# Routing ranks accumulated on TensorE, slot numbers in twelve VectorE operations, and a reordered step behind the experts

## The chip, the cores and the metric

The kernel runs on one core of a Trainium2 chip. The metric is the device time of one execution in microseconds, lower is better. All times below come from one execution recorded by the profiler, unless they are called a median of runs.

## The reference

The input x is 2048 tokens by 1024 features, float32. Two layers are added to it one after the other.

```python
# layer 0: quantise x, route each token to 2 of 8 experts
q = L0_cond(x)                        # 8 thresholds pick one of 8 step sizes, round, clip, scale back
logits = q @ gate_w                   # (2048, 8)
topv, topi = top_k(logits, 2); w = softmax(topv)
x = x + sum_k w[k] * (q @ expert_w[topi[k]])          # expert_w: (8, 1024, 1024)
# layer 1: linear with a low-rank adapter per batch row, then a gated linear
y = L1_cond(x)                        # x @ weight.T + bias + scale * adapter
dots = softmax(y @ centroids.T / 0.1) # 64 clusters
hits = dots > 0.01
query_sel = any(hits, axis=1); row_sel = any(hits, axis=0)[assignments]
x = x + where(query_sel[:, None] & row_sel[None, :], y @ w2.T + b2, 0)
```

## The kernel before, in words

Tokens are handled in 16 tiles of 128 (`NT`), in 8 pairs. There are five instruction streams (SyncE and GpSimd start the loads and stores, TensorE multiplies, VectorE and ScalarE do the rest), each written out by hand, and semaphores alone tie them together. Nothing reorders the work: each engine takes its own list in order.

**Stage 1, quantisation** (to about 320 us). VectorE and ScalarE quantise a pair of tiles at a time (`quantise`, `quotients`). TensorE transposes the quantised rows (`turn_q`, L1341), computes the gate logits (`gating`), and folds the two weight matrices of layer 1 into one (`product`), which goes to DRAM as `m_dram`.

**Stage 2, routing** (about 320 to 350 us). `choose` (L971 to L987) finds the two experts of each token and writes the one-hot sum `hotC`, first for 14 tiles, then for the last two. TensorE multiplies `hotC` once with a triangle (`tri`, ranks inside a tile, into `psl`) and once with `ones` (counts per tile, into `psg`). VectorE copies the counts and sums them over the tiles by a doubling scan (`scan`, L996), then over the experts by a second one, in tiles of 128 slots, and so gets a slot for each (token, choice): L1006 to L1029, nearly all of it a chain in which each operation waits for the one ahead. Each slot is split into tile and place by integer shifts and masks. From these come one-hots `hotB` (place, 128 x 32 per partition), `hotA` (tile) and `hotX` (tile times token number). 32 small products of `hotX` and `hotB` (`placed`) give `toku`, the token of each slot (L1055). VectorE computes the tables of the expert stage (`mt_need`, `mt_par`, `used`, `fills`, `freeat`, L1040 to L1053) while they run. GpSimd then gathers the first rows (L561).

**Stage 3, experts** (about 350 to 784 us). The rows sorted by expert form tiles of 128 slots; 36 of them are used here. For each tile TensorE transposes the gathered rows (`turn_rows`, L1396), ScalarE takes the high part, VectorE (tiles 0 and 1, `lower_first`) or GpSimd (later tiles, `rest`, L568) the low part, and TensorE does three products per 128 features and half row, 48 matmuls a tile (`multiply`, L1247, the line of the helper `mm`). A tile's accumulator is `main[:, b]`. VectorE makes each expert's high and low weights in `wslots` from a ring of four staged chunks (`lower`, L1068, and the copy at L1103), two experts at a time in two slots; chunk by chunk TensorE waits for `exp_lo`. Its order at the start is: the 8 chunks of expert 0 (`lower_first(0)` after four), then the 8 chunks of expert 1, with `lower_first(1)` after the second, then experts 2 and on. Before tile 0's products the transposes of both tiles 0 and 1 stand in TensorE's list.

**Stage 4, the step behind the experts** (784 to 820 us). When expert 6 is done, SyncE loads the folded matrix from `m_dram` in 8 chunks, two outstanding at a time (L458). ScalarE copies the high parts (L843), VectorE takes the low ones (`merged`, L1114), six ahead of the first sum and two behind it. GpSimd gathers the two expert rows of each token once every `y_dram` row is stored (L605). VectorE adds them (`total`, L1133, L1137), TensorE transposes the result (`turn_x1`, L1450), ScalarE and VectorE split it (`high`, L816; `low`, L1142). The order on VectorE is `total(0)`, the last two `merged`, `total(1)`, `low(0)`, `low(1)`. Both transposes use the same accumulator `pst`, so that of tile 1 waits for `low(0)`, and the first product of layer 1 stands behind both.

**Stage 5, layer 1** (820 us to the end). A loop over pairs (`pair` on TensorE and ScalarE, `whole` on VectorE) runs product, low-rank heads and scores, softmax test, and the store of each tile. After the last pair come, in order: the last tile's sum (L1158, L1164), the count of hit clusters, `cselb`, two products with `pickT`, a minimum over the row choice (L1226), and `flag` (L1227). If the flag is 1, as here, nothing more is done; all engines read it.

## Time and profile before

| | us |
|---|---|
| median of 3 runs | 1047.31 |
| the runs | 1045.05, 1049.88, 1047.31 |
| the profiled execution, its own time | 1045.7 |
| its span in the profile | 1043.9 |
| TensorE matmul busy | 898.3 |
| VectorE busy | 589.9 |
| ScalarE busy | 468.2 |
| GpSimd busy | 213.9 |

The span runs from the first to the last recorded instruction; 1.8 us of the execution's own time lie outside it. Busy time is a sum over stages that have different limits, so the stages are read one by one: the chain of waits (followed back from the last instruction) says which engine each stretch hangs on, the timeline what every engine does in it, and the granted clock of TensorE whether it runs at 2.4 GHz (1.00) or 1.2 GHz (0.50). "Idle" in brackets is the time in which an engine did nothing ahead of an instruction, and what ended it.

### The profile page before, as it was taken

Reading aid. Unit: us, or ns where it says so; the run is one execution under the profiler, and the core shown is the slowest. Engines: PE = TensorE matmul, PEld = TensorE weight load, DVE = VectorE, ACT = ScalarE, POOL = GpSimd, SP = SyncE. Lnnn points to the kernel's source line nnn. Section 1 sums busy time; section 2 is a strip of 40 time slices with the busy share of each in tenths; the row PEclk is TensorE's granted clock in tenths of the full one; section 3 lists DMA queues with packets and bytes.
Section 4 is the critical chain, followed back from the end, with each engine's and each line's share of the span. In section 5 each row is a group of like instructions: output and inputs, shape, how many; then the busy total and the mean of one; then the engine's idle time right before and its main releaser. Section 6 shows DMA issues by size and latency. Waiting matters only on the chain.

```text
span 1043.9 us, 13186 instructions
## 1 busy us (share of the span) xinstructions
PE 898.3 (86%) x4141; PEld 692.1 (66%) x4142; DVE 589.9 (57%) x582; ACT 468.2 (45%) x427; POOL 213.9 (20%) x196
## 2 busy tenths in 40 slices
PE   2687499399364698999999999999992999999997
PEld 2454355255243586888888888888881888887785
DVE  7999999999998899490000006000006454455543
ACT  6998989999885221222222222222215212212220
POOL 3000101011000233343322233322302221122200
PEclk9988799799686699999999999999995999999999
DMA  8413524122148368584222224422237344444410
GB/s 240 145 42 143 190 84 154 67 111 108 42 161 295 129 246 300 192 327 163 80 100 81 100 80 161 149 80 101 81 125 245 103 149 149 169 169 169 157 60 40
DMA packets 50504, 148.43 MB, mean 142 GB/s; under 512 B 15600, under 2 KB 15600, under 8 KB 50288
## 3 DMA queue, kind: packets, MB, share of 16 engines
q1 hardware_dynamic: 32480, 82.73, 22.7%
q0 software_dynamic: 12384, 45.98, 12.7%
q10 hardware_dynamic: 5616, 19.41, 4.6%
q8 instruction: 14, 0.23, 0.1%
q14 instruction: 10, 0.08, 0.0%
HBM read 106.32 MB, written 45.45 MB: 145 GB/s over the span
## 4 chain that ended last, share of the span: by engine, by line
PE 60%; DVE 26%; issue 6%; ACT 5%; DMA 2%; DVEq 1%; POOL 0%; ACTq 0%; POOLq 0%
PE main L1247 52%; DVE qrow L941 11%; DVE buckets L922 5%; PE pst L1396 3%; PE psg L1247 2%; DVE mask L917 2%; DVE qrow L932 2%; DVE wslots L1103 1%; PE pst L1450 1%; DVE wslots L1068 1%; ACT buckets L706 1%; ACT buckets L701 1%; DVE yout L922 1%; DVE gring L922 1%; DMA par<-n_L_cond_scaling_factors 1%
## 5 line engine op out<-in xcount | busy, mean ns | idle before, releaser
L1247 PE MATMUL main<-wslots,split 128*128 (+1 forms) x2496 | 590.1, 395 | 3.6 <-DVE wslots L1068 3.6
L1247 PEld LDWEIGHTS main<-wslots,split 128*128 128x128 f32 x2496 | 466.9, 189 | 103.1 <-issue 7.3
L777 ACT COPY yout<-main 128x1024 f32<-128x1024 f32 x36 | 36.5, 1013 | 300.1 <-PE main L1247 300.1
L1103 DVE CAST wslots<-stage 128x1024 fp32r<-128x1024 f32 x48 | 44.8, 933 | 179.2 <-PE main L1247 177.6
L1247 PE MATMUL main<-raw,stage 128*128 128x512 f32 x288 | 135.6, 627 | 11.8 <-DVE qrow L941 10.2
L568 POOL TENSOR_TENSOR split<-gring,split 128x1024 fp32r<-128x1024 f32 x34 | 86.0, 2529 | 253.1 <-ACT gring L771 253.1
L1247 PEld LDWEIGHTS main<-raw,stage 128*128 128x128 f32 x288 | 57.3, 205 | 78.6 <-issue 66.2
L941 DVE COPY_PREDICATED qrow<-mask,buckets 128x2048 f32<-128x2048 uint8 x39 | 96.7, 2479 | 0.7
L1114 DVE TENSOR_TENSOR wslots<-wslots 128x1088 fp32r<-128x1088 f32 x8 | 9.9, 1297 | 133.6 <-ACT wslots L843 133.6
L701 ACT ACTIVATE buckets<-xa,par 128x2048 int32<-128x2048 f32 x40 | 80.6, 2016 | 0.0
L706 ACT ACTIVATE buckets<-buckets,par 128x2048 f32<-128x2048 int32 x40 | 80.0, 2013 | 0.0
L1341 PE MATMUL pst<-ident,qrow 128*128 128x128 f32 x120 | 20.4, 325 | 57.6 <-DVE qrow L941 56.9
L1068 DVE TENSOR_TENSOR wslots<-stage,wslots 128x1024 fp32r<-128x1024 f32 x48 | 65.1, 1356 | 1.7
L1341 PEld LDWEIGHTS pst<-ident,qrow 128*128 128x128 f32 x120 | 17.0, 172 | 59.1 <-DVE qrow L941 57.6
L922 DVE TENSOR_SCALAR buckets<-buckets,par 128x2048 f32<-128x2048 f32 x40 | 54.0, 1350 | 0.0
L820 ACT CAST lowr<-stage 48x256 fp32r<-48x256 f32 x8 | 3.2, 403 | 108.2 <-DVE stage L1148 108.2
L770 ACT CAST split<-pst 128x1024 fp32r<-128x1024 f32 x34 | 34.5, 1016 | 27.7 <-ACT yout L777 23.9
L522 POOL DMA_DIRECT2D stage<-in_L_cond_weight x8 | 16.2, 2024 | 137.8 <-PE psg L1247 122.5
L554 POOL DMA_INDIRECT tin<-q_dram,idx x34 | 37.7, 1108 | 28.2 <-POOL idx L551 26.7
L1396 PE MATMUL pst<-ident,tin 128*128 128x128 f32 x280 | 37.2, 277 | 6.5 <-DMA tin<-q_dram,toku 6.5
L1396 PEld LDWEIGHTS pst<-ident,tin 128*128 128x128 f32 x280 | 33.3, 142 | 11.1 <-DMA tin<-q_dram,toku 6.7
L917 DVE TENSOR_SCALAR mask<-mag,par 128x2048 uint8<-128x2048 f32 x28 | 36.1, 1289 | 0.0
(208 smaller groups left out, 921.5 us busy)
## 6 DMA issues: line engine op xcount, KB each, us to landing
stage<-in_L_ffn_expert_w SPq DMA_DIRECT2D x48, 512.0 KB, 4.9
y_dram<-yout ACTq DMA_DIRECT2D x36, 512.0 KB, 2.6
q_dram<-qrow SPq DMA_DIRECT2D x8, 1024.0 KB, 4.7
raw<-in_L_ffn_expert_w SPq DMA_DIRECT2D x16, 512.0 KB, 5.2
stage<-in_x SPq DMA_DIRECT2D x16, 512.0 KB, 5.2
out<-yout SPq DMA_DIRECT2D x16, 512.0 KB, 2.7
xa<-in_x SPq DMA_DIRECT2D x7, 1024.0 KB, 5.0
m_dram<-mev POOLq DMA_DIRECT2D x8, 544.0 KB, 3.3
```

Of the source, the lines that this page charges most:

```text
L554: nc.gpsimd.indirect_dma_start(out=to[:, b, :], out_offset=None, in_=source, in_offset=bass.IndirectOffsetOnAxis(ap=idx[:, n, b:b + 1], ax ...
L568: nc.gpsimd.tensor_tensor(split[:, b, 1, :, :], gring[:, b, :].rearrange("p (k i) -> p k i", k=KC), splitf[:, b, 0, :, :], ALU.subtract).t ...
L701: nc.scalar.activation(wide(bucket[g]).bitcast(I32), wide(xa[:, p % 2, :, :]), ACT.Copy, scale=by(par2[:, 1, :], g)).then_inc(steps_ready, 1)
L706: nc.scalar.activation(wide(bucket[g]), wide(bucket[g]).bitcast(I32), ACT.Copy, scale=by(par[:, 1, :], g)).then_inc(scaled, 1)
L917: V.tensor_scalar(wide(mask[:, g % 4, :, :]), wide(magnitude[p % 2]), by(par2[:, 0, :], g), None, ALU.is_gt)
L922: V.tensor_scalar(wide(bucket[g]), wide(bucket[g]), by(par2[:, 2, :], g), by(par2[:, 3, :], g), ALU.max, ALU.min).then_inc(clipped, 1)
L941: last = V.copy_predicated(row, wide(mask[:, g % 4, :, :]), wide(bucket[g]))
L1068: V.tensor_tensor(expart(wslots, odd, 1)[:, c, :], whole, expart(wf, odd, 0)[:, c, :], ALU.subtract).then_inc(exp_lo, 1)
L1103: V.tensor_copy(expart(wslots, odd, 0)[:, c, :], stage[:, c % RING, :]).then_inc(exp_hi, 1)
L1247: return nc.tensor.matmul(o, l, r, start=start, stop=stop)
L1341: last = nc.tensor.transpose(main[:, 1, k * P:(k + 1) * P] if t == NT - 1 else pst[:, k, :], qrow[:, t // 2 % 2, t % 2, k * P:(k + 1) * P] ...
L1396: last = nc.tensor.transpose(main[:, 1, k * P:(k + 1) * P] if second else pst[:, k, :], tin[:, b, k * P:(k + 1) * P], ident[:, :])
```

## The change

**Ranks.** TensorE now sums over the tiles. 17 groups of 8 columns lie in `psg`: `hotZ` (zeros) opens them, the triangle product adds each tile's own ranks, and for each tile t a product of `ones` with that tile's `hotC`, repeated by a stride of zero, adds its counts to the groups of all later tiles and to the total. The products of the first 14 tiles wait for `hots_first` and stand behind the last `gating`; three more follow `hots_ready`. VectorE's scans go.

**Slots.** Integer conversions and shifts give way to a float rounding by adding and subtracting 12582912. The sum over experts is one product with a triangle `upto` and one reduction.

**One-hots.** `hotA` and `hotX` come first, then `hotB` in two halves; TensorE starts its 16 products of a half when that half is there. They go to `psl`.

**Tables.** `fills` goes, `freeat` gets a ninth column for the folded matrix.

**First tile.** The transposes of tile 1 move from ahead of tile 0's products into their middle, ahead of chunk 4.

**Step behind the experts.** The loads of the folded matrix start part by part while expert 6's last tile still runs, four outstanding. VectorE does `low(0)` ahead of `total(1)`. Tile 1's transposes use `main[:, 1]` and stand in the middle of tile 0's product, which waits chunk by chunk for `m_lo`. The first pair is written out ahead of the loop.

**End.** The cluster count, the row choice and its minimum move into the last pair, ahead of the last tile's final products; the last tile's sum and store are done in two halves.

```diff
-            dve.wait_ge(counted, 1)
-            chain(V.tensor_copy(rbuf[:, 5, :, :], psg[:, 0:P]...))
-            s = scan(5, 6, 7, NT, lambda buf, lo, hi: rbuf[:, buf, lo:hi, :])
-            ...
-            s = scan(0, 1, 2, E, lambda buf, lo, hi: sc[:, buf, lo:hi])
+            chain(V.tensor_scalar(sc[:, 1, :], psg[:, P:P + E], P / 2 - 0.5, 1.0 / P, ALU.add, ALU.mult))
+            chain(V.tensor_scalar(sc[:, 0, :], sc[:, 1, :], ROUND, ROUND, ALU.add, ALU.subtract))
+            chain(V.tensor_tensor(part[:, :, :], sc[:, 0:1, :].broadcast_to((P, E, E)), upto[:, :, :], ALU.mult))
+            ends = sc[:, 2, :]
+            chain(V.tensor_reduce(ends, part[:, :, :], axis=AX.X, op=ALU.add))
             chain(V.tensor_tensor(sc[:, 3, :], ends, sc[:, 0, :], ALU.subtract))
...
-            chain(V.tensor_copy(sli[:, :, :], slots[:, :, :]))
-            chain(V.tensor_scalar(sli2[:, 0, :, :], sli[:, :, :], 7, None, ALU.logical_shift_right))
-            chain(V.tensor_scalar(sli2[:, 1, :, :], sli[:, :, :], P - 1, None, ALU.bitwise_and))
-            V.tensor_copy(shi[:, :, :], sli2[:, 0, :, :])
-            chain(V.tensor_copy(slo[:, :, :], sli2[:, 1, :, :]))
+            chain(V.tensor_scalar(slin[:, :, :], slots[:, :, :], 0.5 - P / 2, 1.0 / P, ALU.add, ALU.mult))
+            chain(V.tensor_scalar(shi[:, :, :], slin[:, :, :], ROUND, ROUND, ALU.add, ALU.subtract))
+            chain(V.scalar_tensor_tensor(slo[:, :, :], shi[:, :, :], -float(P), slots[:, :, :], ALU.mult, ALU.add))
...
-            V.tensor_tensor(hotB[:, :, :], rowB[:, :, :], flat(slo[:, :, :])..., ALU.is_equal)
             chain(V.tensor_tensor(hotA[:, :, :], ...
             V.tensor_tensor(hotX[:, :, :], ...
+            for n in range(2):
+                V.tensor_tensor(hotB[:, :, n * NT:(n + 1) * NT], rowB[:, :, 0:NT],
+                                slo[:, n:n + 1, :].broadcast_to((P, P, NT)), ALU.is_equal
+                                ).then_inc(slots_half, 1)
@@ TensorE, routing
+            rank(0, ones, hotZ[:, :, :], True)
+            rank(0, tri, hotC[:, 0:early, :], False)
+            for t in range(early):
+                earlier(t, t + 1)
             pe.wait_ge(hots_ready, 1)
+            rank(early, tri, hotC[:, early:NT, :], False)
+            for t in range(early, NT):
+                last = earlier(t, t + 1)
+            last.then_inc(counted, 1)
@@ TensorE, first tiles
                     for k in range(KC):
                         if begin and k == KC // 2:
+                            turn_rows(1, 1, 1)
                             pe.wait_ge(t_lo, 1)
...
-            for b in range(2):
-                turn_rows(1, b, b)
+            turn_rows(1, 0, 0)
@@ SyncE
-            need = sp.value_load(fills[0:1, 0:1], min_val=1, max_val=PARTS * MT + 1)
-            sp.wait_ge(tile_done, need)
             sp.wait_ge(m_store, 16 * KC)
-            for k in range(KC):
-                if k >= 2:
-                    sp.wait_ge(m_in[k % 2], 16 * (k // 2))
-                sp.dma_start(w2part(wf, 1)[:, k, :], m_dram[:, k, :]).then_inc(m_in[k % 2], 16)
+            for k, part in enumerate(M_PART):          # (0, 1, 1, 2, 2, 3, 3, 3)
+                if k == 0 or part > M_PART[k - 1]:
+                    need = sp.value_load(freeat[0:1, part, E:E + 1], min_val=1, max_val=PARTS * MT + 2)
+                    sp.wait_ge(tile_done, need)
+                if k >= 4:
+                    sp.wait_ge(m_in[k % 4], 16)
+                sp.dma_start(w2part(wf, 1)[:, k, :], m_dram[:, k, :]).then_inc(m_in[k % 4], 16)
@@ VectorE, behind the experts
+            low(0, 0)
             total(0, 1, 1)
-            low(0, 0)
             low(1, 1)
@@ TensorE, layer 1
+                if isinstance(i, int) and i == 0:
+                    product1(0, 0, 0, KC // 2)
+                    turn_x1(1, 1)
+                    product1(0, 0, KC // 2)
...
             turn_x1(0, 0)
-            pe.wait_ge(x1_lo, 1)
-            turn_x1(1, 1)
-            pe.wait_ge(m_lo, KC)
-            with pe.Fori(0, NT // 2 - 1) as i:
+            pair(0, True)
+            with pe.Fori(1, NT // 2 - 1) as i:
@@ TensorE, last pair
+                    product1(2 * i + 1, 1, 3, 6)
+                    pe.wait_ge(cacc_ready, 1)
+                    mm(psl[0:CL, 0:1], caccb[:, :], ones[:, 0:1], True, True).then_inc(clu_done, 1)
+                    product1(2 * i + 1, 1, 6, 7)
+                    pe.wait_ge(csel_ready, 1)
+                    mm(main[:, 0, 0:NB], cselb[:, :], pickT[:, 0:NB], True, True)
+                    mm(main[:, 0, NB:H], cselb[:, :], pickT[:, NB:H], True, True).then_inc(rowsel_done, 1)
+                    for o, lo, hi in heads(1):
+                        for sp_, mp in ((0, 0), (0, 1), (1, 0)):
+                            mm(o, split[:, 1, sp_, KC - 1, :], w2part(wslots, mp)[:, KC - 1, lo:hi], False, False)
+                        mm(o, lowr[LOW3, P:2 * P], bwx[LOW3, lo:hi], False, True).then_inc(last_half, 1)
@@ VectorE, last pair
+                    row_choice()
+                    row_flag()
+                    last_result()
@@ VectorE, last tile
+            def last_result():
+                ...
+                for h in range(2):
+                    at = slice(h * NB, (h + 1) * NB)
+                    dve.wait_ge(last_half, h + 1)
+                    V.tensor_tensor(yout[:, 1, at], main[:, 1, at], biasx[:, at], ALU.add).then_inc(half_out, 1)
+                    dve.wait_ge(half_out, h + 1)
+                    V.scalar_tensor_tensor(yout[:, 1, at], yout[:, 1, at], qsel[:, t:t + 1], tile_of(x1, t)[:, at],
+                                           ALU.mult, ALU.add).then_inc(half_ready, 1)
```

## Rows read from the trace of the kernel before

**Rows 1.** Chain of waits, 310 to 445 us: start, duration, engine, tile, line.
```profile
360.99 6.81 DVE wslots L1068 x6
...
400.61 7.35 PE main L1247 x24
```
**Rows 2.** Timeline, routing: start, duration, engine, line, operation, shapes, [idle before].
```profile
326.98 0.17 ACT L659 COPY logit<-psl 128x8 f32<-128x8 f32 x1 [3.73 <-PE psl L1247]
...
329.84 0.31 PE L1247 MATMUL psg<-hotC,ones 128*128 128x128 bf16 x1
330.19 0.29 DVE L1006 COPY rbuf<-psg 128x128 f32<-128x128 f32 x1 [0.47 <-PE psg L1247]
...
334.63 0.43 DVE L1021 TENSOR_TENSOR rbuf<-rbuf 128x256 f32<-128x256 f32 x1
...
336.50 2.29 DVE L1033 TENSOR_TENSOR hotB<-rowB,slo 128x4096 f16<-128x4096 f16 x1
338.71 0.80 DVE L1035 TENSOR_TENSOR hotA<-tileB,shi 128x1248 f16<-128x1248 f16 x1
...
340.27 0.44 DVE L1040 TENSOR_TENSOR mt_cmp<-mt_row,sc 128x273 f32<-128x273 bf16 x1
...
340.41 2.83 PE L1247 MATMUL psg<-hotX,hotB 128*128 128x39 f16 x32 [10.25 <-DVE hotX L1037]
...
342.80 0.18 DVE L1053 CAST slotu<-slots 128x32 uint32<-128x32 f32 x1
343.27 0.20 DVE L1055 CAST toku<-psg 128x39 uint32<-128x39 f32 x1 [0.29 <-PE psg L1247]
```
**Rows 3.** Timeline, the first two tiles of the experts.
```profile
351.55 0.69 DVE L1075 TENSOR_TENSOR split<-pst,split 128x512 fp32r<-128x512 f32 x1 [2.64 <-ACT split L760]
...
352.52 1.97 PE L1396 MATMUL main<-ident,tin 128*128 128x128 f32 x8 [0.83 <-DMA tin<-q_dram,toku]
...
354.14 8.15 PE L1247 MATMUL main<-wslots,split 128*128 x28
354.53 1.01 ACT L765 CAST split<-main 128x1024 fp32r<-128x1024 f32 x1 [2.21 <-PE main L1396]
...
359.77 1.22 DVE L1082 TENSOR_TENSOR split<-main,split 128x1024 fp32r<-128x1024 f32 x1
```
**Rows 4.** Source line L1422, TensorE's queue: ns min/median/max, first and last start us.
```profile
L1422 PEldq EVENT_SEMAPHORE  x36: 51/51/51, 353.9 to 771.7; - x36
```
**Rows 5.** Windows of 2 us: busy by engine (instructions), PEclk, DMA share, GB/s.
```profile
356.00:358.00 2.00, 2.00 (x7) 1.60 (x6) 2.00 (x3) 0.00 (x0) 1.13 (x1) 0.65 0.15 37
...
810.00:812.00 2.00, 2.00 (x7) 1.54 (x7) 1.82 (x3) 0.00 (x0) 1.32 (x2) 0.66 0.23 94
```
**Rows 6.** Chain of waits, 780 to 870 us.
```profile
785.70 5.42 DMA y_dram<-yout
...
808.19 12.44 PE main L1247 x48
...
838.36 10.91 PE main L1247 x48
```
**Rows 7.** Timeline, the step behind the experts.
```profile
788.68 7.40 DVE L1114 TENSOR_TENSOR wslots<-wslots 128x1088 fp32r<-128x1088 f32 x6 [133.62 <-ACT wslots L843]
...
798.68 1.28 DVE L1137 SCALAR_TENSOR_TENSOR gring<-tin,wts,gring 128x1024 f32<-128x1024 f32 x1 [0.94 <-DMA tin<-y_dram,slotu]
...
804.95 1.22 DVE L1142 TENSOR_TENSOR split<-pst,split 128x1024 fp32r<-128x1024 f32 x1
```
**Rows 8.** The page's DMA issues: KB each, median us from issue to landing.
```profile
y_dram<-yout ACTq DMA_DIRECT2D x36, 512.0 KB, 2.6
...
out<-yout SPq DMA_DIRECT2D x16, 512.0 KB, 2.7
```
**Rows 9.** Timeline, the end.
```profile
1038.57 1.28 DVE L1164 SCALAR_TENSOR_TENSOR yout<-yout,qsel,x 128x1024 f32<-128x1024 f32 x1
...
1042.59 0.15 DVE L1227 CAST flag<-smx 128x1 int32<-128x1 f32 x1
```

More of the change, by code:

```diff
@@ L287, in build @@
         m_lo = sem("m_lo")
-        m_in = [sem(f"m_in{i}") for i in range(2)]
+        m_in = [sem(f"m_in{i}") for i in range(4)]
         xc_in = [sem(f"xc_in{i}") for i in range(2)]
@@ L467, in _ @@
                 store(2 * i + 1, 1)
-            for b in range(2):
-                store(NT - 2 + b, b)
-            for b in range(2):
-                sp.wait_ge(out_store[b], 16 * NT // 2)
+            store(NT - 2, 0)
+            for h in range(2):
+                sp.wait_ge(half_ready, h + 1)
+                sp.dma_start(out[rows(NT - 1), h * NB:(h + 1) * NB], yout[:, 1, h * NB:(h + 1) * NB]
+                             ).then_inc(half_store, 16)
+            sp.wait_ge(out_store[0], 16 * NT // 2)
+            sp.wait_ge(out_store[1], 16 * (NT // 2 - 1))
+            sp.wait_ge(half_store, 32)
             sp.wait_ge(flag_ready, 1)
@@ L866, in _ @@
             V.memset(ones[:, :], 1.0)
+            V.memset(hotZ[:, :, :], 0.0)
             V.tensor_scalar(tri[:, :], rowi[:, :], parti[:, :], None, ALU.is_gt)
@@ L1379, in _, with rank, earlier @@
             gating(NT - 1)
-            pe.wait_ge(gate_out, NT)
+            def rank(o, stationary, moving, start):
+                return nc.tensor.matmul(psg[:, o * E:o * E + moving.shape[1] * E].rearrange("p (t e) -> p t e", e=E),
+                                        stationary[:, :], moving, start=start, stop=False, skip_group_check=True)
+            def earlier(t, first):
+                return rank(first, ones, hotC[:, t:t + 1, :].broadcast_to((P, NT + 1 - first, E)), False)
+            early = NT - PAIR
+            pe.wait_ge(hots_first, 1)
+            pe.wait_ge(prod_out, KC)
+            rank(0, ones, hotZ[:, :, :], True)
+            rank(0, tri, hotC[:, 0:early, :], False)
+            for t in range(early):
+                earlier(t, t + 1)
             pe.wait_ge(hots_ready, 1)
-            each = hotC[:, :, :].rearrange("p t e -> p (t e)")
-            mm(psl[:, 0:P], tri[:, :], each, True, True)
-            mm(psg[:, 0:P], ones[:, :], each, True, True).then_inc(counted, 1)
-            pe.wait_ge(slots_ready, 1)
+            rank(early, tri, hotC[:, early:NT, :], False)
+            for t in range(early, NT):
+                last = earlier(t, t + 1)
+            last.then_inc(counted, 1)
             for n in range(2 * NT):
-                last = mm(psg[:, 0:MT], hotB[:, :, n], hotX[:, :, n], n == 0, n == 2 * NT - 1)
+                if n % NT == 0:
+                    pe.wait_ge(slots_half, n // NT + 1)
+                last = mm(psl[:, 0:MT], hotB[:, :, n], hotX[:, :, n], n == 0, n == 2 * NT - 1)
             last.then_inc(placed, 1)
@@ L1434, in multiply @@
                             last.then_inc(tile_done, 1)
-            for b in range(2):
-                turn_rows(1, b, b)
+            turn_rows(1, 0, 0)
             for b in range(2):
@@ L1448, in turn_x1 @@
                 pe.wait_ge(x1_ready, t + 3)
+                second = isinstance(t, int) and t == 1
                 for k in range(KC):
-                    last = nc.tensor.transpose(pst[:, k, :], gring[:, b, k * P:(k + 1) * P], ident[:, :])
+                    last = nc.tensor.transpose(main[:, 1, k * P:(k + 1) * P] if second else pst[:, k, :],
+                                               gring[:, b, k * P:(k + 1) * P], ident[:, :])
                 last.then_inc(x1_T, 1)
```

111 lines of the change are left out of this document (56 added, 55 removed).

## The prediction

> **What bounds the kernel now.** I read the chain of waits first, to see which engine each stretch hangs on, then the timeline of the three stretches that the change touches, and last the granted clock there. The chain is VectorE's in routing, from the counts to the one-hots [rows 2]. From the first tile on it is VectorE's again: it makes the low part of tile 1 and then the weights of experts 1 to 3 without a pause [rows 1], until TensorE, which has reached tile 3, gets the chunks it waits for at 400.61. Only from there to 784 us does TensorE set the time. Behind the experts the chain runs store, gather, sum, transpose, low part, transpose, product [rows 6, 7]; at the end it is VectorE's tail [rows 9]. So a gain in routing counts only if VectorE keeps it until tile 3.
>
> **Routing.** Removed: all of VectorE from 330.19 to 336.50 [rows 2], 6.31 us. Added: eleven chained operations. Priced by rows 2, each with 0.03 us to the next: three on 8 elements and three on 32 at 0.18 (the row of 32 elements), 1.26 together; two on 64 at 0.22 (between 0.18 for 32 and 0.29 for 128), 0.50; one on 128 at 0.29, 0.32; two on 256 at 0.43, 0.92. Sum 3.0: 3.3 us less. `hotA` and `hotX` are unchanged (338.71 to 340.27). `hotB` in halves: a line through 4096 elements in 2.29 and 1248 in 0.80 gives 1.22 for 2048, overlapping by 0.08, so 2.28 for both against 2.21. The trace has no such operation whose rows are only 16 elements long; the bounds are 1.2 and 2.3 a half (the latter at the pace of the float rows, 0.43 for 256 less 0.29 for 128, 1.1 ns an element). I take the first, since `hotB` before has the same types and unit steps.
>
> The Trainium skill (VectorE: DVE Perf Modes, section "Mode 2×_1P — pack two bf16 into one 32-bit read") asks for 16-bit types and a step of one, which the halves still have; its tier table gives 1224 ns for 2048 elements in that mode and 2293 ns without. By the first the sum stays as it is, by the second it is the third rival.
>
> The tables then start at 337.0 in place of 340.27. TensorE's placement, 2.83 us, can begin with the first half at 335.95 and ends at 338.8. Before, VectorE waited 0.29 for it; now VectorE is last: its tables take 2.71 us (340.27 to 342.98) less one operation, to 339.65. `toku` starts at 339.7, against 343.27: **3.6 us earlier**. Splitting `hotB` is thus worth 0.3 us, since the tables take the place of the products.
>
> What hides the rest: the 16 early rank products stand behind the last gate product (its result is read at 326.98) and `counted` came from a product begun at 329.84, so there are 2.9 us for them. 32 products of the placement took 2.83, 0.09 each at the same half clock: 1.4 us. Bounds: that, and 0.31 each as for the single one, 5 us, which would be 2.1 late. I take the first, they are issued back to back. Three small products follow instead of two: nothing. `hotZ`, `upto` and their iota run where VectorE and GpSimd wait. Nearer bounds for all of routing: 1.3 to 3.9 us earlier.
>
> **First tile.** This is where I look for the catch. Before, tile 1's transposes began at 352.52, ScalarE converted them at 354.53, and VectorE took the low part at 359.77 without waiting, after six chunks [rows 3]. Now the transposes stand behind 24 of tile 0's 48 products. In the old numbers: half of tile 0 is ready at 352.24 [rows 3]. TensorE's queue must load two values; before, it passed from 352.52 to 353.9 with that [rows 4], 1.4 us, so the products start at 353.8 instead of 354.14: nearly nothing is won. 24 products at full clock are 5.46 us (10.91 for 48, [rows 6]). The clock is low: it rose at 357.4 (0.65 over the window to 358 is 0.6 us of full clock) 4.9 us after TensorE took up work at 352.52, and behind the experts at 811.4, 5.1 us after the second transposes began [rows 5, 6]. So about 5.0 us pass at half speed and cost 2.5. The transposes are then at full clock, about 0.95 (half of 1.97), the conversion 1.1 with its hand-off. 353.8 + 5.46 + 2.5 + 0.95 + 1.1 = 363.8. VectorE wants it at 359.8 and its list has it behind the second chunk of expert 1 still: it **waits 4.0 us**, and behind it queue the rest of expert 1 and experts 2 and 3, which TensorE waits for at 400.61. TensorE gains nothing of its own here. Bounds: 2.5 (products from 352.3) and 8.3 (half clock throughout: 354.1 + 10.9 + 1.97 + 1.1 = 368.1). No gain is possible, as VectorE did not wait before. GpSimd's gather for tile 3 now waits for these transposes too, but its rows are needed a tile later.
>
> So the 3.6 us of routing are spent again before tile 3.
>
> **Behind the experts.** The eight loads now start with parts of the last tile of expert 6, the first three quarters of a tile (some 8 us) earlier, and all should be down before the last tile's store at 785.70. That store took 5.42 [rows 6] beside the loads, against a median of 2.6 [rows 8]; so the gathers start 2.8 us earlier. But VectorE has its six low parts to finish first, at 796.08 [rows 7], and those hang on ScalarE, which comes to its copies behind the last tile's conversion as before. The two sums (1.28 each and hand-offs) then end at 798.75 instead of 799.96: **1.2 us**; bounds 0 and 1.25.
>
> Then the order. Before, 799.96 to the first product at 808.19 is 8.2 us. Now: transposes 2.0, ScalarE's conversion 1.05, low part 1.25 (VectorE has the two late chunks done by then), hand-offs 0.1: 4.4. The product starts 3.8 earlier. Given back: tile 1's transposes inside it, 0.95; and the clock, for the product took 12.44 against 10.91 when warm [rows 6], 1.5 lost, but without transposes just ahead it spends all 5.0 us of low clock itself and loses 2.5, another 1.0. Net **1.9 us**; bounds 0.9 to 2.9 for a low stretch of 3 to 7 us. Tile 1's low part is ready some 2 us before the heads ask for it. Peeling the first pair costs nothing if code arrives in time, as it does in all loops here. Together 3.1 (0.9 to 4.1).
>
> **End.** Before, the last sum ended at 1039.85 [rows 9] and the tail went on to `flag` at 1042.74. Now the cluster work and two row products sit in TensorE's list, about 0.6 us more, where VectorE has a gap; VectorE's minimum (1.2) ends at 1037.05. Its four half operations of 0.7 end at 1039.85 again, no earlier. What follows is a store, 2.7 for a whole tile [rows 8], less for half the bytes, so 1042.3 to 1042.5, and then the same reading of `flag`. **0.4 us** earlier (bounds 1.2 earlier, 0.8 later).
>
> **Sum** against the profiled execution, 1045.7 us (span 1043.9 and 1.8 outside): -3.6 + 4.0 - 1.2 - 1.9 - 0.4 = -3.1, so 1042.6. The median of the runs shown, 1047.31, lies 1.6 above it: **1044.2 us**. The likeliest case alone reaches from 1041.5 to 1047.5.
>
> **The rivals.**
>
> *The routing gain carries.* VectorE's wait at tile 1 is filled or does not reach tile 3: the loss of 4.0 is absent. 1047.3 - 7.1 = 1040.2. For it: TensorE starts tile 0 with one transposing fewer ahead. Against it: rows 1 show VectorE's pieces from 360.99 to TensorE's at 400.61 in one chain. 0.23.
>
> *The low clock decides.* If the clock does not rise while TensorE does the first 24 products, VectorE's wait is 8.3 in place of 4.0: -3.6 + 8.3 - 3.5 = +1.2, 1048.5, slower than before. It turns to the slower side once that wait exceeds 7.1 us. For it: the new order leaves a pause of 2 us between tile 0's transposes and its products, where before work followed at once. Against it: behind the experts there was a pause of 4 us at that place and the clock rose all the same [rows 5, 6]. 0.10.
>
> *The halves of `hotB` lose the fast pace,* 2.3 each: the tables start 2.2 later, -0.9 in all, 1046.4. For it: rows of 16. Against it: same types, same steps. 0.10.
>
> The likeliest has 0.57. The range 1039.5 to 1049 takes in the first two rivals' times and leaves a little on either side of them.
>
> **Chances.** What a measurement of this kernel can tell from no change is about 0.5%, 5.2 us. Faster by more needs the first rival, most of its 0.23, and the good edge of the likeliest case: 0.29. Slower by more needs the second rival at its worst and a loss at the loops' code: 0.05. Within: 0.66.
>
> **What the profile after would show.** Routing: `toku` 3.6 us earlier, VectorE the one it waits for. First tile: idle time of some 4 us ahead of L1082's operation, with ScalarE's conversion as its end; TensorE's 24 products of tile 3 at 400.6 plus 0.4, or minus 3.6 if the first rival holds. Behind the experts: the last `y_dram` store lands in 2.6, the first product starts 5.0 us less far behind that store's start (785.70), and the heads 3.1. End: last half ready 2.7 behind the end of TensorE's work as before. I am wrong if VectorE does not idle at tile 1, if the clock rises more than 1.5 us off, or if the gap behind the experts shrinks by less than 1 or more than 4 us.

## The result, and the profile after

The kernel after takes 1043.49 us (median of 20 runs), the one before 1045.12 (20 runs): a ratio of 0.9983, 95% interval 0.9976 to 0.9990, so 1.0 to 2.5 us faster. The forecast was 1044.2 us in a range of 1039.5 to 1049. The profiled execution of after has a span of 1041.9 us, against 1043.9. The spans' difference of 2.0 us can be divided at four places which both traces show:

| stretch | before | after | difference | forecast |
|---|---|---|---|---|
| start to `toku` | 343.27 | 339.29 | −4.0 | −3.6 |
| `toku` to tile 4's products | 65.57 | 70.36 | +4.8 | +4.0 |
| tile 4 to the last store of `y_dram` | 376.86 | 376.85 | 0.0 | 0 |
| that store to the heads of layer 1 | 34.93 | 32.44 | −2.5 | −3.1 |
| heads to the end | 223.27 | 222.96 | −0.3 | −0.4 |
| sum | | | −2.0 | −3.1 |

Routing gained what it should, and the stretch right behind it spent more than that. (Tiles are counted from 0; `toku` is the table of the token of each slot, with which the gathers begin.) First the timeline of after in routing (start, duration, engine, line, operation, shapes, count, [idle before it and what ended it]), which answers to [rows 2]:

```profile
326.87 1.09 PE L1402 MATMUL psg<-hotC,ones 128*128 128x128 bf16 x14
...
329.88 0.17 DVE L1015 TENSOR_SCALAR sc<-psg 128x8 f32<-128x8 f32 x1 [0.25 <-PE psg L1402]
...
332.89 0.81 DVE L1031 TENSOR_TENSOR hotA<-tileB,shi 128x1248 f16<-128x1248 f16 x1
...
334.46 2.35 DVE L1036 TENSOR_TENSOR hotB<-rowB,slo 128x2048 f16<-128x2048 f16 x2
...
335.74 2.81 PE L1266 MATMUL psl<-hotX,hotB 128*128 128x39 f16 x32 [5.89 <-DVE hotB L1036]
336.73 0.44 DVE L1040 TENSOR_TENSOR mt_cmp<-mt_row,sc 128x273 f32<-128x273 bf16 x1
...
339.29 0.19 DVE L1054 CAST toku<-psl 128x39 uint32<-128x39 f32 x1
```

From VectorE's first look at the counts to `hotA` there are 3.0 us in eleven operations (L1015 to L1028), where before 6.3 passed from L1006 to `hotB`. The fourteen count products lie ahead of that look, hidden. The placement starts inside `hotB`, with its first half, and `toku` has no bracket: it waits for nobody, as VectorE's tables are last.

Then the first two tiles, answering to [rows 3]:

```profile
347.77 0.69 DVE L1074 TENSOR_TENSOR split<-pst,split 128x512 fp32r<-128x512 f32 x1 [2.85 <-ACT split L773]
...
350.10 8.45 PE L1266 MATMUL main<-wslots,split 128*128 x24 [2.19 <-issue]
358.39 1.04 PE L1431 MATMUL main<-ident,tin 128*128 128x128 f32 x8
...
359.46 1.02 ACT L778 CAST split<-main 128x1024 fp32r<-128x1024 f32 x1 [10.93 <-PE main L1431]
...
360.51 1.23 DVE L1081 TENSOR_TENSOR split<-main,split 128x1024 fp32r<-128x1024 f32 x1 [4.45 <-ACT split L778]
```

Read it from the bottom: VectorE idles 4.45 us ahead of tile 1's low part, ended by ScalarE, which idled 10.93 for the transposes, which stood behind 24 products. In [rows 3] the same operation had no idle time.

The granted clock (windows of 2 us; the last three numbers are clock, DMA share, GB/s) answers to [rows 5]:

```profile
352.00:354.00 2.00, 2.00 (x6) 1.61 (x5) 2.00 (x3) 0.00 (x0) 0.00 (x0) 0.50 0.15 55
354.00:356.00 2.00, 2.00 (x6) 1.52 (x6) 2.00 (x2) 0.00 (x0) 0.00 (x0) 0.52 0.00 0
356.00:358.00 2.00, 2.00 (x11) 1.62 (x10) 0.06 (x1) 0.00 (x0) 0.00 (x0) 1.00 0.00 0
```

It stood at its lower level, 1.2 GHz, until 355.9 (0.52 over the second window is 0.08 us at the full level), 5.8 us after the products' start. Before, 28 products took 8.15 us [rows 3]; here 24 take 8.45, against 5.46 at the full level.

The chain of waits of after, in order of time, from the first tiles on; it answers to [rows 1] and [rows 6]:

```profile
374.54 6.49 DMA stage<-in_L_ffn_expert_w
...
388.51 5.43 DMA stage<-in_L_ffn_expert_w
...
405.78 2.99 PE main L1266 x12
...
409.65 10.90 PE main L1266 x48
...
786.50 3.61 DMA y_dram<-yout
...
798.46 1.30 DVE gring L1136
...
799.80 1.97 PE pst L1486 x8
...
804.17 8.42 PE main L1266 x24
812.59 0.87 PE main L1486 x8
...
818.94 2.82 PE psg L1266 x24
```

Two loads of staged weights, which the chain of before did not name, are now in it; ahead of the copy behind the first one VectorE idles 1.12 us, ahead of that behind the second its idle time has no bracket.

One more thing lies inside the stretch up to tile 4. VectorE hands TensorE the chunk for the second half of tile 3 at 401.98, where it was 400.61 before: measured from `toku` that is 5.35 us more, not 4.8. TensorE gives 0.56 back. Both times it had waited 2.90 us for the chunk, but only before did the clock fall then. The two windows, before first:

```profile
402.00:404.00 2.00, 2.00 (x6) 0.50 0.97 346
...
402.00:404.00 2.00, 2.00 (x9) 1.70 (x10) 1.97 (x3) 0.00 (x0) 0.00 (x0) 1.00 1.01 363
```

The second half of tile 3 took 7.35 us before (24 products without a break) and 6.79 after (two times 12, with a wait of 0.82 between them).

Behind the experts the store lands in 3.61 us instead of 5.42, the transposes of tile 0 begin 13.30 behind that store's start (before 14.3), the first product 17.67 (before 22.49). The transposes of tile 1 stand in the middle of that product, and its first half took 8.42.

The end, answering to [rows 9]:

```profile
1034.39 1.23 DVE L1204 TENSOR_REDUCE smx<-main 128x1 f32<-128x1024 f32 x1 [1.42 <-PE main L1266]
...
1035.81 0.69 DVE L1191 TENSOR_TENSOR yout<-main,biasx 128x512 f32<-128x512 f32 x1
...
1037.92 0.75 DVE L1193 SCALAR_TENSOR_TENSOR yout<-yout,qsel,x 128x512 f32<-128x512 f32 x1
```

The minimum and `flag` stand ahead of the last halves. VectorE ends at 1038.7, against 1042.7, but now a store follows it. From the last tile's heads to the end of the span, 22.25 us pass, against 22.59.

### The profile page after: what moved, and what is told of

The parts are those of the page before. It is cut to its first block, busy times and chain, and to the rows that moved or that the text cites. A ratio compares the mean times of both kernels' runs of the same rounds, so it can differ in the third digit from the quotient of the medians.

```text
span 1041.9 us, 13201 instructions
## 1 busy us (share of the span) xinstructions
PE 900.3 (86%) x4158; PEld 691.5 (66%) x4159; DVE 589.4 (57%) x568; ACT 468.6 (45%) x427; POOL 207.1 (20%) x197
## 4 chain that ended last, share of the span: by engine, by line
PE 60%; DVE 25%; issue 5%; ACT 5%; DMA 3%; DVEq 0%; POOL 0%; ACTq 0%; SPq 0%; POOLq 0%
PE main L1266 53%; DVE qrow L957 11%; DVE buckets L938 5%; PE pst L1431 3%; PE psg L1266 2%; DVE mask L933 2%; DVE qrow L948 2%; PE pst L1486 1%; DMA stage<-in_L_ffn_expert_w 1%; DVE wslots L1067 1%; DVE wslots L1102 1%; ACT buckets L719 1%; ACT buckets L714 1%; DVE yout L938 1%; DVE gring L938 1%
## 5 line engine op out<-in xcount | busy, mean ns | idle before, releaser
L1266 PE MATMUL main<-raw,stage 128*128 128x512 f32 x288 | 138.6, 638 | 11.0 <-DVE qrow L957 9.6
L581 POOL TENSOR_TENSOR split<-gring,split 128x1024 fp32r<-128x1024 f32 x34 | 83.3, 2450 | 251.8 <-ACT gring L784 251.8
L1067 DVE TENSOR_TENSOR wslots<-stage,wslots 128x1024 fp32r<-128x1024 f32 x48 | 65.1, 1355 | 1.7
L535 POOL DMA_DIRECT2D stage<-in_L_cond_weight x8 | 12.5, 1565 | 141.6 <-PE psg L1266 126.2
```

The lines of the kernel that those rows point to most:

```text
L581: nc.gpsimd.tensor_tensor(split[:, b, 1, :, :], gring[:, b, :].rearrange("p (k i) -> p k i", k=KC), splitf[:, b, 0, :, :], ALU.subtract).t ...
L1067: V.tensor_tensor(expart(wslots, odd, 1)[:, c, :], whole, expart(wf, odd, 0)[:, c, :], ALU.subtract).then_inc(exp_lo, 1)
L1266: return nc.tensor.matmul(o, l, r, start=start, stop=stop)
```

## The experiments

The theory after the result: routing's gain is real and is spent at tile 1, because its transposes stand behind 24 products while VectorE's list has the low part early. Rival: from `toku` to tile 4 something else binds (staging loads, the clock), and the transposes' place is innocent. All ratios are to the kernel before on the same chip, 5 to 12 runs of each kernel. "Half of 3" is the start of the second half of tile 3's products, which is when VectorE has made the weights for it; "tile 4" is the start of tile 4's products; "between" is from `toku` to tile 4.

| kernel | median us | ratio, 95% interval | `toku` | half of 3 | tile 4 | between |
| --- | --- | --- | --- | --- | --- | --- |
| before | 1045.12 | 1 | 343.27 | 400.61 | 408.84 | 65.57 |
| after | 1043.49 | 0.9983 (0.9976 to 0.9990) | 339.29 | 401.98 | 409.65 | 70.36 |
| e1_turn_ahead | 1039.03 | 0.9936 (0.9922 to 0.9950) | 339.07 | 396.60 | 404.64 | 65.57 |
| e11_ahead_again, same kernel | 1039.13 | 0.9937 (0.9924 to 0.9951) | 339.47 | 397.33 | 406.44 | 66.97 |
| e2_low_late | 1039.73 | 0.9938 (0.9924 to 0.9952) | 339.69 | 398.48 | 406.69 | 67.00 |
| e3_before_turn_moved | 1049.27 | 1.0032 (1.0019 to 1.0044) | 342.50 | 403.57 | 411.80 | 69.30 |
| e8_routing_alone | 1042.61 | 0.9962 (0.9947 to 0.9977) | 339.31 | 397.83 | 406.06 | 66.75 |
| e9_turn_at_2 | 1040.31 | 0.9946 (0.9928 to 0.9964) | 338.90 | 398.69 | 406.92 | 68.02 |
| e10_ahead_and_filled | 1036.61 | 0.9909 (0.9890 to 0.9928) | 339.02 | 396.24 | 404.44 | 65.42 |
| e12_filled_again, same kernel | 1038.27 | 0.9931 (0.9917 to 0.9944) | 339.36 | 394.71 | 402.33 | 62.97 |
| e4_step_order_old | 1045.63 | 0.9998 (0.9987 to 1.0008) | 339.86 | 401.57 | 409.82 | 69.96 |
| e5_m_late | 1044.93 | 0.9991 (0.9982 to 1.0000) | 338.29 | 400.68 | 408.92 | 70.63 |
| e6_one_hotb | 1043.92 | 0.9980 (0.9971 to 0.9988) | 338.94 | 402.35 | 410.02 | 71.08 |
| e7_end_old | 1043.71 | 0.9978 (0.9968 to 0.9989) | 339.27 | 401.86 | 410.11 | 70.84 |

Two things move "between" by up to a microsecond or more, whatever the edit. From half of tile 3 to tile 4 nine of the 14 traces take 8.2 us; after, e6 and e12, where the clock did not fall, 7.6 to 7.7, e1 8.0 and e11 9.1. And the first gathered rows land 5.3 us (before) to 6.8 us (e9) after their issue, which delays VectorE's first low part.

**The transposes back ahead (in after).**

```diff
                     for k in range(KC):
                         if begin and k == KC // 2:
-                            turn_rows(1, 1, 1)
                             pe.wait_ge(t_lo, 1)
...
-            turn_rows(1, 0, 0)
+            for b in range(2):
+                turn_rows(1, b, b)
```

> The changed kernel with the transposes of tile 1 put back ahead of tile 0's products. Theory (the moved transposes make VectorE idle 4.4 us at tile 1's low part, and that idle time reaches tile 3): VectorE's idle time there is 0, tile 4 starts about 405 us instead of 409.65, ratio to the kernel before 0.994 (some 4.4 us below the changed kernel). Rival (the staging loads of the expert weights bind experts 2 and 3 anyway, and the idle time at tile 1 only uncovers what they cost): tile 4 starts at 408 to 409.5, ratio 0.997 to 0.998.

Measured: ratio 0.9936, 4.5 us less than after by the medians. The timeline, first tiles:

```profile
350.54 1.01 ACT L778 CAST split<-main 128x1024 fp32r<-128x1024 f32 x1 [2.41 <-PE main L1431]
...
355.58 1.21 DVE L1081 TENSOR_TENSOR split<-main,split 128x1024 fp32r<-128x1024 f32 x1
```

VectorE's operation has no bracket again, and from `toku` to tile 4 the time is what it was before, 65.57. The repeat (e11) has the same ratio and 66.97; the difference is the low clock in tile 3 (8.23 us for its second half, against 7.17). VectorE waits for staging loads here too, 0.35 and 0.89 us, so such waits do not come from the moved transposes alone. The chain of waits of e1 names TensorE's products from 350.50 to 383.00 and VectorE behind that, although VectorE shows no idle time between 348 and 376: with the routing's gain the two lists are about level in the first tiles.

**VectorE's low part two thirds down its list (in after).** Same transposes behind 24 products; only VectorE's order changes. If the idle came from TensorE's side, it would stay.

```diff
                 lower(1, c, raw1[:, c, :])
-                if c == 1:
+                if c == 5:
                     lower_first(1)
```

> The changed kernel with one line different: VectorE takes tile 1's low part after the sixth chunk of expert 1 instead of after the second; the transposes stay where the change put them. Theory: if VectorE's place in its list is what costs, and not the transposes' place on TensorE, the idle time is gone as in the run with the transposes ahead, tile 4 starts about 405 us, ratio 0.994. Rival (the place on TensorE costs by itself, through the later conversion or the longer low clock): tile 4 at 407 or later, ratio 0.996 or above.

```profile
359.45 1.02 ACT L778 CAST split<-main 128x1024 fp32r<-128x1024 f32 x1 [10.33 <-PE main L1431]
...
361.12 1.21 DVE L1081 TENSOR_TENSOR split<-main,split 128x1024 fp32r<-128x1024 f32 x1
...
394.03 1.19 DVE L1102 CAST wslots<-stage 128x1024 fp32r<-128x1024 f32 x1 [2.69 <-DMA stage<-in_L_ffn_expert_w]
```

The conversion is as late as in after, yet VectorE does not idle at tile 1, and the ratio is that of e1 (0.9938). In the trace not all of the gain reaches tile 4: it starts at 406.69, where about 405 was expected (the rival had 407 or later), mainly because VectorE waits 2.69 us for a staging load at 394.03. So the loss was two lists that no longer fitted each other: either may be mended, and by the times of the whole kernel both ways are worth the same.

**The moved transposes alone, in the kernel before.** The edit of e1 in reverse.

```diff
                         if begin and k == KC // 2:
+                            turn_rows(1, 1, 1)
                             pe.wait_ge(t_lo, 1)
...
-            for b in range(2):
-                turn_rows(1, b, b)
+            turn_rows(1, 0, 0)
```

> The kernel before with only the transposes of tile 1 moved into the middle of tile 0's products. Theory: VectorE idles about 4 us at tile 1's low part and tile 4 starts as much later (413 us instead of 408.84), ratio 1.004. Rival (the move is harmful only beside the faster routing, because of the loads that still run then): no more than 1 us later, ratio 1.000 to 1.001.

```profile
353.07 7.19 PE L1247 MATMUL main<-wslots,split 128*128 x24 [2.15 <-issue]
...
362.22 1.23 DVE L1082 TENSOR_TENSOR split<-main,split 128x1024 fp32r<-128x1024 f32 x1 [3.14 <-ACT split L765]
```

Slower than before, 1.0032: without the routing's gain to pay for it, the move is a plain loss. From `toku` to tile 4 it costs 69.30 − 65.57 = 3.7 us, and the idle is 3.14, where about 4 was expected of both. It is smaller than in after (4.45) because these 24 products took 7.19 us and not 8.45.

**Routing alone.** The kernel after with all but the new ranks, slots, tables and halves put back: both transposes ahead, the loads, the step's order and the end of before.

```diff
-M_PART = (0, 1, 1, 2, 2, 3, 3, 3)
+M_PART = (3, 3, 3, 3, 3, 3, 3, 3)
...
-            turn_rows(1, 0, 0)
+            for b in range(2):
+                turn_rows(1, b, b)
```

> The changed routing alone: ranks, slots and one-hots as changed, everything behind them (first tile, early loads, order of the step, end) as before. Theory: toku 4.0 us earlier than before (339.3) and all of it kept to tile 4 (404.9), ratio 0.996. Rival (the staging loads of experts 2 and 3 take part of it back): tile 4 at 406 to 407, ratio 0.997 to 0.998.

```profile
348.76 0.69 DVE L1070 TENSOR_TENSOR split<-pst,split 128x512 fp32r<-128x512 f32 x1 [3.83 <-ACT split L769]
```

Measured: 0.9962, as the theory said, 4.0 us less than before by the ratio and 3.0 by the two medians, with `toku` 4.0 us earlier than in before's trace. The trace has tile 4 at 406.06, as the rival said and not the 404.9 of the theory, so 1.2 of the 4.0 us are gone there. But the rival's cause is not in it: no idle time of VectorE's is ended by a staging load. It idles 3.83 us ahead of its first low part, where it was 2.64 before [rows 3]; that is the 1.2, and the first rows had landed 6.5 us after their issue instead of 5.3. So VectorE hands the gain on for the most part or whole, and an execution's gather may take some of it.

**The transposes behind 12 products instead of 24 (in after).** This asks whether it is the number of products ahead that sets the idle, or any break in tile 0.

```diff
+                        if begin and k == CP:
+                            turn_rows(1, 1, 1)
                         if begin and k == KC // 2:
-                            turn_rows(1, 1, 1)
                             pe.wait_ge(t_lo, 1)
```

> The kernel after with one edit: the eight transposes of tile 1 stand behind 12 of tile 0's 24 first products (at chunk 2) instead of behind all 24. Theory (VectorE's idle is set by the number of products between the half that is ready and the transposes): 12 products at the low clock, some 4.2 us of the 8.45, go from ahead of the transposes to behind them, so VectorE's wait of 4.45 us at its first remainder of tile 1 falls to 0.5 or less, tile 4 begins at 405.5 to 406 (after: 409.65), and the ratio is 0.994 to 0.9945. Rival (any place inside tile 0's products costs about the same, since the products behind are then late): the wait at the remainder, or one at tile 0's conversion that takes its place, is 3 us or more, and the ratio 0.998.

```profile
350.97 4.91 PE L1266 MATMUL main<-wslots,split 128*128 x12 [2.16 <-issue]
355.72 1.03 PE L1431 MATMUL main<-ident,tin 128*128 128x128 f32 x8
...
357.84 1.23 DVE L1081 TENSOR_TENSOR split<-main,split 128x1024 fp32r<-128x1024 f32 x1 [0.87 <-ACT split L778]
```

The number of products sets it: the idle is 0.87 and the ratio 0.9946. The idle was forecast at 0.5 or less; 12 products ran 4.91 us, longer than half of 8.45, since all the low clock falls into the first ones. Tile 4 came 0.9 later than forecast, which the gather explains: the first rows of `q_dram` landed 6.8 us after issue instead of 5.5, and VectorE idled 4.14 ahead of its first low part instead of 2.85.

**Both mended: the transposes ahead, and VectorE's idle before the first low part filled.** With the loss gone, VectorE still waits 2.66 us for tile 0's conversion in e1, with two chunks it could work on. The edit of e1 and this one:

```diff
                 lower(0, c, raw0[:, c, :])
-                if c == KC // 2 - 1:
+                if c == KC // 2 + 1:
                     lower_first(0)
```

> The kernel after with the transposes of tile 1 ahead of tile 0's products again (as in the first experiment) and one more edit: VectorE's remainder of tile 0 for expert 0 stands two chunks later in its list, behind chunk 5's work instead of chunk 3's, so that work it could already do fills its idle of 2.66 us. Theory (what VectorE has in its list bounds the stretch until tile 3): the idle goes, tile 4 begins some 2.3 us earlier than in the first experiment (402.3 against 404.64), and the ratio is 0.991 to 0.9915. Rival (the staging loads of experts 2 and 3 bind there, whatever VectorE does): it gains no more than 1 us on the first experiment, and the ratio is 0.9927 or more.

Measured: ratio 0.9909, as the theory said, but a trace as the rival said. The timeline of VectorE:

```profile
348.31 0.69 DVE L1074 TENSOR_TENSOR split<-pst,split 128x512 fp32r<-128x512 f32 x1 [1.40 <-ACT split L773]
...
390.58 2.39 DVE L1102 CAST wslots<-stage 128x1024 fp32r<-128x1024 f32 x1 [1.47 <-DMA stage<-in_L_ffn_expert_w]
```

VectorE's idle at tile 0 is smaller than e1's 2.66 us, but at 390.58 it waits 1.47 for a staging load, and tile 4 starts at 404.44, only 0.2 ahead of e1's. The two kernels had been timed on different chips, so they were run once more side by side.

> The kernel of the first experiment once more, on the same chip and beside the same runs of before as the next one, since those two were compared across two sessions: their times differ by 2.4 us (ratios 0.9936 and 0.9909), their traces by 0.2 us at tile 4 (404.64 and 404.44). Theory (filling VectorE's idle is worth some 2 us): this one at 0.993 to 0.9945, and the next one 0.002 or more below it. Rival (a staging load ends the wait at chunk 4 of tile 3, so filling the idle is worth 1 us at most): the two within 0.001 of each other.

> The kernel with the transposes ahead and VectorE's idle filled once more, beside the one above. Theory: 0.9905 to 0.992 and at least 0.002 below the one above; its trace has tile 4 at 402.5 to 403.5. Rival: within 0.001 of the one above, tile 4 at 404 to 404.7, and the wait for DMA at VectorE's copy of a staged slot grows by what the idle ahead of the first remainder loses.

Now the ratios were 0.9937 and 0.9931, as the rival said, and the trace as the theory said:

```profile
379.80 2.12 DVE L1102 CAST wslots<-stage 128x1024 fp32r<-128x1024 f32 x1 [0.68 <-issue]
...
402.08 10.23 PE L1266 MATMUL main<-wslots,split 128*128 x44
```

In this execution no bracket of VectorE's between 376 and 402 names a staging load; tile 4 starts at 402.33 in the chain, 4.1 ahead of e11's, where VectorE waited 1.39 for the load. Of these 4.1, 1.5 are the clock: the second half of tile 3 took 6.75 us here and 8.23 in e11. VectorE's own part is the 2.6 by which that half starts earlier (394.71 against 397.33). So the traces bear out each answer once: the filled idle is handed on when the load of the next chunk lands in time, and is partly taken back by the load when not.

The profiled executions show it in their own times, 1038.18 us for e10's and 1035.82 for e12's, of one kernel. Over both sessions the mean of 11 runs of the filled kernel is 1037.15 us and of 10 runs of the other 1039.05: 1.9 us, near the 2.3 of the theory, but the single comparisons gave 2.4 and 0.9, and in the one made side by side the two intervals overlap. How much the filling adds to e1, and whether it does in every session, stays open. That this version beats both before and after does not, with 0.9890 to 0.9928 and 0.9917 to 0.9944.

**The order behind the experts put back (in after).** Loads and end stay new.

```diff
-            low(0, 0)
             total(0, 1, 1)
+            low(0, 0)
...
             turn_x1(0, 0)
+            pe.wait_ge(x1_lo, 1)
+            turn_x1(1, 1)
+            pe.wait_ge(m_lo, KC)
```

> The changed kernel with the old order in the step behind the experts: both transposes ahead of the first product of layer 1, through the same accumulator, and low(0) behind total(1); the early loads stay. Theory (order worth 1.9 us): the heads' products of the first pair start 34 us behind the last y_dram store instead of 32.4, ratio 1.000. Rival (order worth nothing, since the moved transposes and the low clock give it all back): 32.4, ratio 0.998 as the changed kernel.

```profile
786.71 3.82 DMA y_dram<-yout
...
798.55 1.29 DVE gring L1136
...
806.09 1.97 PE pst L1486 x8
808.05 12.78 PE main L1266 x48
```

The chain of waits; the transposes in it are those of tile 1, which now stand ahead of the product. The first sum ends 13.1 us behind the store's start, as in after, but the first product starts at 21.3 instead of 17.67, and the heads at 34.12 instead of 32.44. The new order is worth 1.7 us, where 1.9 was forecast. The whole kernel agrees: 0.9998 against 0.9983.

**The early loads put back (in after).** Order and end stay new.

```diff
-M_PART = (0, 1, 1, 2, 2, 3, 3, 3)
+M_PART = (3, 3, 3, 3, 3, 3, 3, 3)
...
-                if k >= 4:
-                    sp.wait_ge(m_in[k % 4], 16)
+                if k >= 2:
+                    sp.wait_ge(m_in[(k - 2) % 4], 16 * ((k - 2) // 4 + 1))
```

> The changed kernel with all eight loads of the folded matrix started at the end of expert 6, two outstanding, as before. Theory (the early loads free the DMA engines for the last store and the gathers, worth 1.0 us after VectorE's bound): the store lands in 5.4 instead of 3.6 us, the first transposes of layer 1 start 14.3 us behind the store instead of 13.3, ratio 0.999 to 0.9995. Rival (VectorE's low parts bind, worth nothing): 13.3, ratio 0.998.

```profile
785.78 4.90 DMA y_dram<-yout
...
800.34 1.97 PE pst L1486 x8
804.72 7.14 PE main L1266 x24
```

The store lands 1.3 us later than in after (4.90 against 3.61; 5.4 was expected), and the transposes begin 14.56 behind its start against 13.30: 1.3 us for the loads, forecast 1.2. The heads nevertheless stand at 32.44 as in after, because here the 24 products took 7.14 us against 8.42, a matter of when the clock rose. In the whole kernel the loads are worth 0.8 us by the ratios (0.9991 against 0.9983), and the two intervals overlap.

**One `hotB` (in after).**

```diff
-            for n in range(2):
-                V.tensor_tensor(hotB[:, :, n * NT:(n + 1) * NT], rowB[:, :, 0:NT],
...
+            V.tensor_tensor(hotB[:, :, :], rowB[:, :, :], flat(slo[:, :, :]).unsqueeze(1).broadcast_to((P, P, n2)),
```

> The changed kernel with hotB in one operation, all 32 products behind it. Theory: TensorE's 2.8 us then end 0.3 us behind VectorE's tables instead of ahead of them, so toku is 0.3 us later and the ratio is 0.9985 (0.2 to 0.4 us above the changed kernel, at the edge of what can be told). Rival (halves cost more than they give, two fixed parts): no later or earlier, same ratio as the changed kernel, 0.998.

```profile
333.74 2.28 DVE L1035 TENSOR_TENSOR hotB<-rowB,slo 128x4096 f16<-128x4096 f16 x1
336.08 2.83 PE L1264 MATMUL psl<-hotX,hotB 128*128 128x39 f16 x32 [6.96 <-DVE hotB L1035]
...
338.94 0.20 DVE L1052 CAST toku<-psl 128x39 uint32<-128x39 f32 x1 [0.36 <-PE psl L1264]
```

VectorE waits for TensorE again, 0.36. From the counts to `toku` there are 338.94 − 329.16 = 9.78 us, against 9.41 in after: splitting gives 0.37 us, forecast 0.3. The time of the whole kernel does not resolve it (0.9980 against 0.9983).

**The old end (in after).** `row_choice` and `row_flag` behind the last sum, TensorE's three small products behind its last product, one whole last store.

```diff
                 add(2 * i, 0)
+                result(i, 2 * i + 1, 1)
+                add(2 * i + 1, 1)
...
                 else:
                     row_choice()
                     row_flag()
-                    last_result()
```

> The changed kernel with the old end: last tile whole, cluster count and row choice behind it. Theory: from the last heads' products (24 of psg) to the end of the span 23.0 us as before against 22.6 with the new end, ratio 0.9985. Rival (the waits put into TensorE's last products cost as much as the end gives): the same 22.6, or less.

The tail from the last heads to the end of the span is 22.56 us, against 22.25 in after and 22.59 before: 0.3 us, where 0.4 was expected (as 23.0 against 22.6), which the whole kernel's time does not resolve either (0.9978).

## Why the prediction was right, and where it was off

**What bounds it.** That VectorE holds the chain until tile 3 was the step on which all hung, and e1, e2, e3 and e8 show it from four sides: of 4.0 us won in routing 3.0 to 4.0 arrive (e8) when nothing is put in VectorE's way, and 3.1 to 4.5 us of idle at tile 1 are lost whole. The surest is e2, which changes VectorE's list alone. "Without a pause" was a little too strong even for before, where VectorE idles 0.67 us ahead of its copy at 395.22, and the prediction put the waits for staging loads at nothing, though they take 0.9 to 2.7 us in ten of the table's 14 traces (none in before, e8, e9 and e12).

**Routing.** −4.0 instead of −3.6, because VectorE saw the counts 0.3 us sooner (329.88 against 330.19 [rows 2]), so that the tables start at 336.73 where 337.0 was put, and `toku` follows 2.56 us behind them where 2.65 was put. The slot chain took the 3.0 us forecast; the rank products are hidden (14 in 1.09 us, 0.08 each: the lower bound was the right one). The halves of `hotB` took 2.35 us for both, 1.2 each, so the third rival is out. By the tier table of the Trainium skill (VectorE: DVE Perf Modes, section "The perf-mode tier table (the rule you actually need)") a two-input operation on 2048 16-bit elements in SBUF takes 1224 ns. The trace agrees, with 2.35 us for two, so rows of 16 elements did not cost them the pace.

**First tile.** The place and the mechanism were right: VectorE idles at L1081, ended by ScalarE. The term was too small: 4.45 instead of 4.0 us of idle, and 4.8 instead of 4.0 up to tile 4. The products start at 350.10 − 347.77 = 2.3 us behind the operation at L1074, as expected from 353.8 − 351.55. The low clock cost 8.45 − 5.46 = 3.0 us and not 2.5; that is nearly the whole error of the idle time. Behind it two things that the sum did not have work against each other. VectorE waits 1.12 us for a staging load ahead of its copy at 381.05, so that TensorE gets the second half of tile 3 at 401.98, 1.4 us later than before, where 0.4 was forecast. And ahead of that half the clock fell in before's trace but not in after's, which gives 0.56 back. The smaller waits on the way cancel to some 0.2 us. That 4.8 came out so near to 4.0 is in part luck. So the routing gain was spent entirely, as forecast; the first rival (it carries) falls, and e1 and e8 are what it would have looked like. The second rival (8.3 of idle) falls too, as the clock rose inside the 24 products.

**Behind the experts.** −2.5 instead of −3.1. The store was to land in 2.6 and took 3.61 (4.30 in e2, 3.82 in e4 and e12), so the loads' share was mis-sized in its cause, though not in what it brought: 1.0 in after's trace, 1.3 by e5, forecast 1.2. The first product starts 4.8 us sooner behind the store, forecast 5.0. What failed in size is again the clock: 24 products took 8.42, that is 3.0 lost where 2.5 was put, and the 12.44 of before had lost 1.5.

**End.** −0.3, forecast −0.4. The half stores landed in 2.0 us, a whole one in 2.7.

**The sum.** −3.1 forecast, −2.0 by the spans, −1.6 by the medians, so the gain was half of what was forecast. The low clock is the term that was mis-sized at two places, by 0.5 us each time; the 0.4 us that routing gave beyond its forecast and the other small misses nearly cancel. That the time itself came within 0.7 us (1044.2 against 1043.49) is luck: the forecast stood on the median of three runs of before, 1047.31, where 20 runs have 1045.12, so a start that was 2.2 us too high hid a gain that was 1.5 too large.

## What to carry to other kernels

When an engine's list is the bound, a producer may be moved behind other work only if the bounding engine's list is moved with it: find the instruction that consumes the moved result, and read how long before its turn the result was ready (here 4.2 us, from 355.5 to 359.8 in the kernel before). If the move delays it by more than that, either leave it or put the consumer later; here one number (`c == 1` to `c == 5`) turned 0.9983 into 0.9938. And read each part of a bundle of edits in the trace by its own interval, as one part's loss hides in the others' gain. A single trace is not enough for a microsecond: the gather, the loads and the clock each moved tile 4 by that much between executions.

## What the runs showed of the hardware

**What the low clock costs at a start is not fixed.** The same 24 products, just started after a pause, took 8.45 us (after), 8.19 (e6), 7.93 (e5), 7.89 (e2), 7.87 (e7), 7.46 (e4) and 7.19 (e3) at the first tile. Behind the experts they took 8.42 (after), 8.22 (e6), 7.91, 7.91, 7.73, 7.71, 7.71, 7.47, 7.33 and 7.14 (e5). At the full level they are 5.46. So 1.7 to 3.0 us are lost at each such start; which it is differs by the execution, and a difference between two traces below 1.3 us at such a place says nothing about an edit.

**The same wait may or may not cost the clock.** Ahead of the second half of tile 3 TensorE waits 2.9 us in ten traces. In eight of them the granted clock falls to 0.50 (in before from 402 to 404 us) and the half takes 7.2 to 7.4 us. In after and e6 it stays at 1.00 and the half takes 6.8. What decides this is not shown.

**A copy of VectorE beside a subtraction of GpSimd.** The timeline of after:

```profile
380.41 2.40 POOL L581 TENSOR_TENSOR split<-gring,split 128x1024 fp32r<-128x1024 f32 x1 [5.22 <-ACT gring L784]
381.05 2.31 DVE L1102 CAST wslots<-stage 128x1024 fp32r<-128x1024 f32 x1 [1.12 <-DMA stage<-in_L_ffn_expert_w]
```

The copy takes 0.69 us alone and 2.31 here. It ends at 383.36, 0.55 behind the end of GpSimd's operation, about as if it had begun only then; the next one, at 396.43, also ends 0.55 behind GpSimd's operation. Others take up to 2.9, and the subtraction at L1067 went from 1.23 to 3.3. Three such meetings lie between `toku` and tile 4 in before and in after alike. The Trainium skill (SBUF — State Buffer, section "SBUF: two separate sides") calls the port pair that VectorE and GpSimd share an exclusive lock: of a GpSimd operation and a VectorE one that needs the pair, the one that starts first holds it for its whole instruction. This trace agrees for the two copies, with the 0.55 us.
